# A two-layer graph network on one core: rows kept on chip, results kept on chip, loops written out, four node units moved

## The edit

Twenty-two groups have a place on chip (`kept`) in which their rows stay from round 1 on: what round 1 makes for the own edges is written there and also stored to the table; round 2 takes it from there, adds the rows of x, and leaves the sum there; round 4 adds its result to it. So for these groups round 2 loads no own rows and stores no sum, and round 4 loads none. All 49 results stay on chip until they are scattered, in `kept` or in rings and buffers that are free by then, and the array `result` in HBM is gone, with its stores and loads. The tiles of the preparation are parts of the edges' rings, which makes the room. All loops are written out. The stage "table" has 40 node units, not 44, and "last" 28, not 24.

```diff
+KEPT = 22
...
 def run(engine, quads, parts, program, q=0):
 
-    def body(q, i):
+    for q in range(q, quads):
         for u in range(RING):
-            program(*(NO_GROUPS if part.kind(q) == "off" else part.unit(i, u) for part in parts))
-
-    while q < quads:
-        kinds = [part.kind(q) for part in parts]
-        end = q + 1
-        while "edge" not in kinds and end < quads and [part.kind(end) for part in parts] == kinds:
-            end += 1
-        if end - q > 1:
-            with engine.Fori(q, end) as i:
-                body(q, i)
-        else:
-            body(q, q)
-        q = end
+            program(*(NO_GROUPS if part.kind(q) == "off" else part.unit(q, u) for part in parts))
...
+        kept = sb("kept", [P, KEPT, TILES, P])
+        lent_so_far = [0, 0]
+
+        def lent(rows, n):
+
+            if lent_so_far[1] + n > RING * ROWS:
+                lent_so_far[0], lent_so_far[1] = lent_so_far[0] + 1, 0
+            assert lent_so_far[0] < 7
+            at = lent_so_far[1]
+            lent_so_far[1] += n
+            return ring[lent_so_far[0]][:, :, :, :].rearrange("p s j d -> p (s j d)")[0:rows, at:at + n]
+
+        def lent_parts(rows, k, n):
+            return lent(rows, k * n).rearrange("p (k n) -> p k n", k=k)
+
...
-        q_d = sb("q_d", [CR, CW + 2])
-        Q = {k: sb(f"q_{k}", [CR, CW]) for k in
+        q_d = lent(CR, CW + 2)
+        Q = {k: lent(CR, CW) for k in
              "same next last ones w cnt ws pm cntR wsR pmR deg sd y y2 y3 wsum".split()}
-        q_out = sb("q_out", [CR, 7, CW])
+        q_out = lent_parts(CR, 7, CW)
...
+        def store_z1(sp, c):
+            sp.wait_ge(F["z1"], due(F["z1"], c.n(0)))
+            sp.dma_start(edge_rows(table[2], c), kept_or(z_ring, c)).then_inc(z_out[c.s], 16)
+
+        def store_xx(sp, c):
+
+            if c.g >= KEPT:
+                store_rows(sp, c, F["xx"], xx_dst, b_ring, b_out)
...
+        def kept_or(ring_of_rest, c):
+
+            return kept[:, c.g, :, :] if c.g < KEPT else ring_of_rest[:, c.s, :, :]
+
+        def since(c, first):
+
+            return places(c.g, c.s, first)
...
         def load_own(sp, c, k):
 
+            if k == 2 and c.g < KEPT:
+                return
...
-        def load_more(sp, c, array):
+        def load_more(sp, c, array, first=0):
+            if c.g < first:
+                return
...
         def round_add(dve, c, k):
             rows, done = gathered(k)
             dve.wait_ge(done[c.s], due(done[c.s], FOUR * (c.r + 1)))
-            dve.wait_ge(own_in[c.s], due(own_in[c.s], 16 * (c.r + 1)))
+            if k == 1 or c.g >= KEPT:
+                dve.wait_ge(own_in[c.s], due(own_in[c.s], 16 * (since(c, KEPT if k == 2 else 0) + 1)))
+            own = own_ring[:, c.s, :, :] if k == 1 else kept_or(own_ring, c)
             to = flat(rows[:, c.s, :, :])
-            dve.tensor_tensor(to, to, flat(own_ring[:, c.s, :, :]), ALU.add).then_inc(F["w"], 1)
+            dve.tensor_tensor(to, to, flat(own), ALU.add).then_inc(F["w"], 1)
...
         def round1_z(dve, c):
             dve.wait_ge(F["mU"], due(F["mU"], c.n(0)))
-            if (count := due(z_out[c.s], 16 * c.r)) is not None:
+            if c.g >= KEPT and (count := due(z_out[c.s], 16 * c.r)) is not None:
                 dve.wait_ge(z_out[c.s], count)
-            dve.scalar_tensor_tensor(out=z_ring[:, c.s, :, :], in0=tiles(second_bank(c)[:, :]), scalar=0.0,
+            dve.scalar_tensor_tensor(out=kept_or(z_ring, c), in0=tiles(second_bank(c)[:, :]), scalar=0.0,
                                      in1=per_row(of_group(edge_f[:, D2L, :], c)), op0=ALU.max, op1=ALU.mult)\
                .then_inc(F["z1"], 1)
...
         def round2_xx(dve, c):
             dve.wait_ge(F["v"], due(F["v"], c.n(0)))
             dve.wait_ge(more_in[c.s], due(more_in[c.s], 16 * (c.r + 1)))
-            if (count := due(b_out[c.s], 16 * c.r)) is not None:
+            if c.g >= KEPT and (count := due(b_out[c.s], 16 * since(c, KEPT))) is not None:
                 dve.wait_ge(b_out[c.s], count)
-            if (count := due(F["nG"], c.n(4))) is not None:
+            if c.g >= KEPT and (count := due(F["nG"], c.n(4))) is not None:
                 dve.wait_ge(F["nG"], count)
-            dve.tensor_tensor(flat(b_ring[:, c.s, :, :]), cols(e_U), flat(more_ring[:, c.s, :, :]), ALU.add)\
+            dve.tensor_tensor(flat(kept_or(b_ring, c)), cols(e_U), flat(more_ring[:, c.s, :, :]), ALU.add)\
                .then_inc(F["xx"], 1)
...
+        RESULT_BUFS = [buf[k] for k in (2, 5, 6, 7, 8, 9, 10)]
+
+        def result(c):
+
+
+            g = c.g
+            if g < KEPT:
+                return kept[:, g, :, :]
+            for places_there in ([r[:, s, :, :] for r in (b_ring, c_ring, d_ring) for s in range(RING)],
+                                 [b[:, :, :] for b in RESULT_BUFS], [z_ring[:, s, :, :] for s in range(RING)]):
+                if g < KEPT + len(places_there):
+                    return places_there[g - KEPT]
+                g -= len(places_there)
+            assert c.g >= EG - RING
+            return more_ring[:, c.s, :, :]
+
         def round4_fin(dve, c):
             dve.wait_ge(F["mU"], due(F["mU"], c.n(0)))
-            dve.wait_ge(more_in[c.s], due(more_in[c.s], 16 * (c.r + 1)))
-            if (count := due(z_out[c.s], 16 * c.r)) is not None:
-                dve.wait_ge(z_out[c.s], count)
-            dve.scalar_tensor_tensor(out=flat(z_ring[:, c.s, :, :]), in0=second_bank(c)[:, :], scalar=0.0,
-                                     in1=flat(more_ring[:, c.s, :, :]), op0=ALU.max, op1=ALU.add)\
+            if c.g >= KEPT:
+                dve.wait_ge(more_in[c.s], due(more_in[c.s], 16 * (since(c, KEPT) + 1)))
+            dve.scalar_tensor_tensor(out=flat(result(c)), in0=second_bank(c)[:, :], scalar=0.0,
+                                     in1=flat(kept_or(more_ring, c)), op0=ALU.max, op1=ALU.add)\
                .then_inc(F["xx"], 1)
...
-        SPLIT = 8
-        HELD = RING * 7 + SPLIT
-        assert HELD < EG <= HELD + RING * 4
-        result_rings = [ring[k] for k in (3, 4, 5, 0, 1, 2, 6)]
-        result_in = [b_out[0], c_out[0], d_out[0]] + seg_in
-        split_in = root_in + b_out[1:4] + c_out[1:2]
-        AHEAD = 3
-
-        def load_results(sp, k, g, n):
-            sp.dma_start(result_rings[k][:, 0:n, :, :],
-                         result[g * ROWS:(g + n) * ROWS, :].rearrange("(s j p) d -> p s j d", p=P, j=TILES))\
-              .then_inc(result_in[k], 16)
-
-        def load_results_ahead(sp):
-
-            for s in range(RING):
-                sp.wait_ge(z_out[s], due(z_out[s], 16 * AHEAD))
-            for k in range(AHEAD):
-                load_results(sp, k, RING * k, RING)
-
-        def load_held_results(sp):
-
-            for k in range(AHEAD, 7):
-                load_results(sp, k, RING * k, RING)
-            for k in range(SPLIT):
-                sp.dma_start(buf[k][:, :, :], edge_rows(result, Turn(RING * 7 + k, 0, 0))).then_inc(split_in[k], 16)
-
-        def load_more_results(sp):
-
-            for k in range(-(-(EG - HELD) // RING)):
-                sp.wait_ge(pg_in[k], due(pg_in[k], RING * FOUR))
-                load_results(sp, k, HELD + RING * k, min(RING, EG - HELD - RING * k))
-
         def last_scatter(pool, c, limit):
 
-            if c.g < RING * 7:
-                there, count, rows = result_in[c.g // RING], 16, result_rings[c.g // RING][:, c.s, :, :]
-            elif c.g < HELD:
-                there, count, rows = split_in[c.g - RING * 7], 16, buf[c.g - RING * 7]
-            else:
-                k, s = (c.g - HELD) // RING, (c.g - HELD) % RING
-                there, count, rows = result_in[k], 32, result_rings[k][:, s, :, :]
-            pool.wait_ge(there, due(there, count))
+            pool.wait_ge(F["xx"], left(F["xx"]) - (EG - 1 - c.g))
             stored = pool.value_load(need_i[0:1, c.g:c.g + 1], min_val=1, max_val=NG + RING)
             pool.wait_ge(S["v"], stored)
             limit.set()
-            scatters(pool, c, out, lambda j: rows[:, j, :], limit,
-                     pg_in[c.g // RING] if c.g < RING * 4 else t_scattered[c.s])
+            scatters(pool, c, out, lambda j: result(c)[:, j, :], limit, t_scattered[c.s])
 
         def last_scattered(pool):
-            for k in range(4):
-                pool.wait_ge(pg_in[k], due(pg_in[k], RING * FOUR))
             for s in range(RING):
-                pool.wait_ge(t_scattered[s], due(t_scattered[s], FOUR * (places(EG, s) - 4)))
-
-
-
-        UNITS = {"table": 44, "first": 52, 1: 28, 2: 32, 3: 28, 4: 28, "last": 24}
+                pool.wait_ge(t_scattered[s], due(t_scattered[s], FOUR * places(EG, s)))
+
+
+        UNITS = {"table": 40, "first": 52, 1: 28, 2: 32, 3: 28, 4: 28, "last": 28}
         NODE_UNITS = {"table": UNITS["table"], "first": UNITS["first"], 1: UNITS[1], 2: 0, 3: UNITS[3], 4: UNITS[4], "last": UNITS["last"]}
         NODES, n = {}, 0
...
```

(92 more changed lines are left out.)

## The computation

```python
h = jnp.maximum(_layernorm(x, axis=-1), 0.0)
x = x + _L0_gnn_ref(h, ...)      # three gcn_conv, each: relu(segment_sum((x @ W)[src] * norm, dst) + b), with self loops
h = jnp.maximum(_layernorm(x, axis=-1), 0.0)
x = x + _L1_gnn_ref(h, ...)
# L1: w = edge_weight / sum of edge_weight over the edges of the same dst
#     feat  = relu(h @ W_pool + b_pool);  neigh = segment_max(feat[src] * w, dst)
#     r     = h @ W1_self + neigh @ W1_neigh + b1;  r = relu(r / norm(r))
#     out   = relu(r @ W2_self + segment_mean((r[src] * w), dst) @ W2_neigh + b2)
```

## Where the time went without the edit

| | us |
|---|---|
| median of 3 executions | 2748.78 (2745.71 to 2750.3) |
| the profiled execution | 2746.71, span 2744.9, granted TensorE clock 0.943 |

### Profiler output for the unedited kernel

How to read it: one execution, slowest core, us unless ns; L and a number is a source line. 1 busy time by engine, 2 the same in 40 slices (tenths; PEclk the granted TensorE clock), 3 DMA queues, 4 the chain that set the end, 5 groups by cost and what they waited for, 6 DMA issues and landing times.

```text
span 2744.9 us, 63197 instructions
## 1 busy us (share of the span) xinstructions
PE 2448.8 (89%) x14763; PEld 1779.7 (65%) x14763; DVE 2171.8 (79%) x9010; ACT 2001.9 (73%) x5479; POOL 1791.4 (65%) x1785
## 2 busy tenths in 40 slices
PE   3999989999999999999999677789999999987970
PEld 1666657666666666767776455567777677765650
DVE  6888879888888888979999666668888688875860
ACT  2999878888888888877767566677778765655960
POOL 1777777776666666626775777657664466667747
PEclk8999999999999999999999788899999999998985
DMA  2222346555555555547886999957677587786331
GB/s 57 75 77 77 90 121 174 161 156 156 161 159 158 158 161 161 156 135 205 228 228 192 260 299 298 297 177 234 213 222 224 152 240 244 239 250 203 121 107 61
DMA packets 588111, 486.45 MB, mean 177 GB/s; under 512 B 71258, under 2 KB 485203, under 8 KB 587910
## 3 DMA queue, kind: packets, MB, share of 16 engines
q1 hardware_dynamic: 529734, 394.95, 48.2%
q0 software_dynamic: 56448, 88.86, 12.4%
q10 hardware_dynamic: 1728, 0.59, 0.1%
HBM read 252.98 MB, written 232.77 MB: 177 GB/s over the span
## 4 chain that ended last, share of the span: by engine, by line
PE 65%; POOL 10%; issue 9%; DVE 5%; ACT 4%; SPq 4%; DMA 3%; DVEq 0%; POOLq 0%; ACTq 0%
PE bank L274 13%; POOL node_table L858 7%; PE bank L423 5%; PE bank L537 5%; PE bank L409 5%; PE bank L492 4%; PE bank L904 4%; PE bank L290 4%; PE bank L399 4%; PE bank L510 4%; PE bank L1423 4%; PE bank L1424 3%; PE bank L967 2%; DMA root_ring<-root_rows 2%; POOL out L858 2%
## 5 line engine op out<-in xcount | busy, mean ns | idle before, releaser
L852 POOL DMA_INDIRECT ring<-table,edge_i x784 | 796.0, 1015 | 494.2 <-issue 274.4
L274 PE MATMUL bank<-ident,buf 128*128 128x128 f32 x3136 | 454.3, 284 | 84.2 <-DVE n_nm L517 42.8
L852 POOL DMA_INDIRECT ring<-x,edge_i x392 | 401.2, 1024 | 177.9 <-issue 109.7
L274 PEld LDWEIGHTS bank<-ident,buf 128*128 128x128 f32 x3136 | 378.5, 147 | 194.0 <-issue 183.5
L381 ACT ACTIVATE buf<-ring,n_shift,n_rs 128x128 f32<-128x128 f32 x784 | 321.4, 486 | 7.1 <-DVE n_shift L373 7.1
L474 ACT ACTIVATE buf<-ring,n_shift,n_rs 128x128 f32<-128x128 f32 x784 | 322.1, 492 | 1.2 <-DVE n_shift L466 1.2
L895 DVE TENSOR_TENSOR_SCAN buf<-seg_ring,buf,bank 128x512 f32<-128x512 bf16 x192 | 244.1, 1271 | 51.7 <-PE bank L274 39.7
L858 POOL DMA_INDIRECT node_table<-edge_t,edge_i x196 | 196.1, 1000 | 118.5 <-issue 59.4
L510 PEld LDWEIGHTS bank<-ones_col,buf 128*128 128x128 f32 x1568 | 202.8, 194 | 71.2 <-issue 64.5
L852 POOL DMA_INDIRECT e_pg<-node_table,edge_i x196 | 197.3, 1007 | 59.7 <-issue 59.7
L547 DVE SCALAR_TENSOR_TENSOR ring<-bank,n_rs,bias_two 128x128 f32<-128x128 f32 x784 | 217.9, 340 | 18.5 <-PE bank L537 10.3
(11 more groups left out here) (181 smaller groups left out, 5462.2 us busy)
## 6 DMA issues: line engine op xcount, KB each, us to landing
table<-ring SPq DMA_DIRECT2D x392, 256.0 KB, 2.5
ring<-x SPq DMA_DIRECT2D x196, 256.0 KB
out<-ring SPq DMA_DIRECT2D x196, 256.0 KB
seg_ring<-segment_rows SPq DMA_DIRECT2D x245, 128.0 KB
ring<-table SPq DMA_DIRECT2D x98, 256.0 KB
x_dst<-ring SPq DMA_DIRECT2D x49, 256.0 KB, 3.3
ring<-table,edge_i POOLq DMA_INDIRECT x784
ring<-x_dst SPq DMA_DIRECT2D x49, 256.0 KB, 5.8
```

The source lines that it names most:

```text
L274: last = pe.transpose(to[:, j * P:(j + 1) * P], rows[:, j, :], ident[:, :])
L852: pool.indirect_dma_start(out=to[:, c.s, j, :], out_offset=None, in_=from_, in_offset=index_of(k, c, j), bounds_check=limit.register, oob_ ...
```

## Expected

The prediction took PE, 89% busy, to pace four of five edge stages and the node stages, with three places excepted. Their savings, 50+14+44 = 108 us, gave 2749-108 = 2641 us, range 2605 to 2695.

## On the chip

New time over old: 0.9707, so faster.

| | us |
|---|---|
| before, median of 4 | 2749.54 (2745.71 to 2751.77) |
| after, median of 4 | 2668.82 (2666.52 to 2669.83) |
| ratio | 0.9707, 95% interval 0.969 to 0.9723 |

The change saves 80.7 us; 2641 were forecast, in a range of 2605 to 2695. The page of after, its first lines: busy us (share) and instructions of each engine, then busy tenths in 40 slices.

What follows compares the result with a forecast made beforehand.

Steps and rivals of the forecast that it cites:

- The loop returns: First edge stage: nine returns of 5.4 to 6 us each go when the loop is written out, 50 us.
- The strongest way to the other side, straight code that outruns its fetch: Straight PE code outruns its fetch where DMA is busy: 3.5 us at some fifty quads, 175 us more, 2815 us; slower: 0.04.
- Round 2: Twenty-two groups lose two transfers each: 22 x 0.5 = 11 us, counted as 14 with DMA latency.
- the 3 us put on top for DMA latency: Round 2: perhaps more than 11 us where DMA latency goes too, so 14 us were counted.
- The end: After POOL's last gather at 2445 us, 196 scatters of 1.28 us run unhindered, ending near 2701 against 2745: 44 us.
- The node work: Last stage: four units longer, it loses the idle 2500 to 2527 us and ends earlier, near 2655.
- The start: First stage of all: taking four units from it saves nothing, as POOL's scatters end it at 318 us.

## Afterwards

### Why the prediction was right, and where its sizes were off

**The main cause.** The kernel is 80.7 us faster (2749.5 to 2668.8 us), and two things make up nearly all of it: the loop of the first edge stage, whose return on DVE cost about 50 us in all (nine waits of 3.2 us while instructions were fetched, and matmuls of PE that ran slower for a while after each), and the results of round 4, which no longer go to HBM and back ahead of the final scatters, about 30 us. Round 2 gives 8 us more, and 7 us are lost in the first stage of all. The forecast of 108 us is 28 us too high: 1 in the loops, 6 in round 2, 14 at the end and 7 at the start. All misses lie on the same side, so none made up for another.

**The loop returns: forecast 50 us, measured 49.** The step was read from the chain of waits: four units took 70.4 us with the return and 65 without. In the traces the first edge stage went from 892.5 to 843.5 us. What makes the return slow was not in the forecast. With the loop put back on DVE alone the changed kernel took 2716.1 us, with it put back on PE, ACT and SP and not on DVE 2666.4 us. So it is DVE's return; PE, ACT and SP return at no cost that can be measured. DVE waits there for instructions: behind each of its nine branches an 8 KB packet of the instruction queue starts, and DVE goes on 1.8 to 2.0 us after that start, in the kernel before as in the one with DVE's loop alone. The length of the pass matters. DVE's pass of this stage is 458 records of the trace, waits and register steps included (292 of them are busy instructions), and DVE goes on 3.3 to 4.2 us after the branch; its other loops in the kernel before have passes of 171 to 291 records and go on after 0.2 to 0.35 us. In the first edge stage ACT (268 records), SP (125) and PE (397 matmuls and as many weight loads) go on within 0.4 us. This agrees with the Trainium skill, "Runtime: NRT & Kernel Launch", section "Instruction fetch mechanics": most engines hold 512 instructions and PE 2048, in blocks that are fetched ahead in sequence, and a taken branch to a place that is not held waits for a fetch. The 458 records are fewer than 512, so that count alone would not have foretold the wait; at which length between 291 and 458 it sets in no run shows. The nine waits are about 29 us; the rest of the cost is PE, whose 4907 matmuls of the stage took 832.8 us with DVE's loop and 814.0 without, at a granted clock of 0.95 and 0.98.

**The strongest way to the other side, straight code that outruns its fetch, did not come.** With the loops written out and nothing else the kernel gained only 30.6 us (2745.3 to 2714.8), since the start took 8 us more and round 2 took 313.9 us, not 305.7. But in that round PE did not stand still for longer: its matmuls took longer, at a granted clock of 0.82 instead of 0.87 over the last 24 groups, and in the changed kernel, written out too, these groups took 136.3 us, against 136.2 in the loop. So the cause of these 8 us stays open.

**Round 2: forecast 14 us, measured 7.7 between the traces.** The mechanism was right: the gain lies in the groups that keep their rows. From the round's first gather to DVE's scan of the 25th group it is 141.8 us, where before it was 151.0; behind that nothing is gained (1.4 us are lost by the end of the round). What grew shorter is PE's wait for the small rows that SP loads for each group (`root_rows`), 27.8 us in the round and not 46.1. The step that failed is the size: 0.5 us a group made 11 us, where 9.2 were measured, 0.4 a group, and the 3 us put on top for DMA latency had no row and did not come. With the rows of all groups through HBM and all else changed the kernel took 2679.8 us, 11 us more, and the first 24 groups took 9.7 us more.

**The end: forecast 44 us, measured 29.6.** From the last gather of round 4 to the end it went from 299.8 to 270.2 us. That POOL would scatter without a stop from its last gather, and that this would set the end, was right: the last matmul of the node work is done at 2614 us, POOL at 2656. The node work itself ends 219 us behind that gather, as before, and not some 10 us earlier as forecast, which cost nothing. The term was mis-sized in two places. Scatters were counted at 1.28 us, 251 us in all; they took 259.8, because 24 of them take 1.2 to 1.44 us, not 0.97 (below). And from the end of the last scatter instruction to the end of the span 9.1 us pass where before it was 4.2 and 5 were counted. The trace puts the difference into the DRAIN instruction with which POOL closes the program: it takes 7.58 us, before 2.36, though the last packet of the scatters had ended before it began. With the results on chip it took 7.58 us also where the rows were not kept or a loop was put back; with straight code alone it stayed at 2.36. So it belongs to the results on chip, and its cause stays open.

**The start: forecast no change, measured 6.7 us lost.** That the four moved units save nothing was right for the reason that was given: the stage ends with POOL's scatters into the node table, and with the units moved back the kernel took 2666.6 us. But POOL's own pace was taken as fixed, and the written-out code slowed it: 27 scatters of 196 took over 1.1 us, where 12 had. With the loops back in the first and the last stage of all the count was 12 again, the first gather came 7.4 us earlier, and the kernel took 2656.0 us, with the rest of the 13 us spread over the other stages in steps of 2.3 us or less.

### What to carry to other kernels

Look at a loop's return on each engine by itself: a wait with no releaser on the first instruction of a body, once in each pass, is the return, and it was enough here to write out the engine that showed it. Not every wait without a releaser is a return: in round 2 of the kernel with only its loops written out, DVE's scan has 30.8 us of them and no loop, and the one that ended at 1629.84 us ended 0.2 us after PE's last transpose for that scan. Count also what follows a wait: PE lost about two thirds of the waits' time again, by a lower clock behind them. Where two engines run side by side at periods that nearly fit, the pace of one can lock to the other, so a bound by count times duration needs the long ones counted too. Moving work off an engine gains nothing in a stage that another engine ends: here four node units of 6.85 us went from one such stage to another and the time stood still.

### What the runs showed of the hardware

A scatter of POOL is held by one DVE instruction: the last step of each node unit, which has two operands and its result in SBUF and takes 0.68 us. The timeline of after in the first stage (start, us, engine, line, operation):

```profile
248.09 0.68 DVE L559 SCALAR_TENSOR_TENSOR ring<-ring 128x512 f32<-128x512 f32 x1
248.18 1.44 POOL L862 DMA_INDIRECT node_table<-edge_t,edge_i  x1 [0.30 <-issue]
249.93 0.97 POOL L862 DMA_INDIRECT node_table<-edge_t,edge_i  x1 [0.30 <-issue]
251.20 0.97 POOL L862 DMA_INDIRECT node_table<-edge_t,edge_i  x1 [0.30 <-issue]
252.48 0.97 POOL L862 DMA_INDIRECT node_table<-edge_t,edge_i  x1 [0.30 <-issue]
253.75 0.97 POOL L862 DMA_INDIRECT node_table<-edge_t,edge_i  x1 [0.30 <-issue]
...
254.98 0.68 DVE L559 SCALAR_TENSOR_TENSOR ring<-ring 128x512 f32<-128x512 f32 x1
255.03 1.48 POOL L862 DMA_INDIRECT node_table<-edge_t,edge_i  x1 [0.30 <-issue]
```

The scatter that starts 0.09 us into the DVE instruction has 0.59 us of it ahead and takes 0.47 us longer; the one of 255.03 has 0.63 ahead and takes 0.51 longer. In the kernel before, with loops, DVE and then POOL:

```profile
248.58 0.70 DVE L554 SCALAR_TENSOR_TENSOR ring<-ring 128x512 f32<-128x512 f32 x1
...
262.16 0.68 DVE L554 SCALAR_TENSOR_TENSOR ring<-ring 128x512 f32<-128x512 f32 x1
```

```profile
248.55 0.97 POOL L858 DMA_INDIRECT node_table<-edge_t,edge_i  x1 [0.30 <-issue]
...
262.60 1.09 POOL L858 DMA_INDIRECT node_table<-edge_t,edge_i  x1 [0.31 <-issue]
```

The scatter of 262.60 has 0.24 us ahead and loses 0.12; the one of 248.55 starts 0.03 us ahead of DVE and loses nothing, and DVE takes 0.70 us, not 0.68. So in each of these the loss is what is left of the DVE instruction, less 0.12 us. The Trainium skill, "SBUF — State Buffer", section "Who interferes with whom", has the rule: a DVE instruction with two SBUF inputs contends with a GpSimd instruction that reads SBUF, and who starts second is held. The trace agrees where the scatter starts second: most of the held ones lost about 0.47 us. Where DVE starts second it lost little, 0.02 us in the row above.

New is what follows. A node unit takes 6.85 us, and five scatters take 6.38 (5 x 1.276). One held scatter adds the missing 0.47 us, so POOL stands in the same place of the next unit and is held again, as long as all units are alike. In written-out code they are alike, and in most units one scatter is long. In the loop one unit of four comes about 0.1 us later (248.58 is 6.96 us after the 241.62 of the unit before, not 6.85), POOL slips ahead of DVE, and the chain breaks: in four units one scatter loses 0.47 us and one 0.12. That is why the 196 scatters took 261.7 us in the changed kernel, from the start of the first to the end of the last, and 255.5 before.
